# Splitting the attention operands of a three-stage layer into fp16 instead of fp32r parts, with power-of-two scales found on the chip

## The diff under test

All three-pass products of attention (v, dt, q, k, g, o and the scores) now take fp16 parts. So that fp16's range holds them, each weight matrix is multiplied by a power of two, derived on the chip: v, dt, k, q and o by sums of absolute values, g by its largest absolute value, gnorm by its largest. For this all of Wk, Wq, Wo and Wg (26 chunks of 1 MB) is streamed once more through three staging slots, ScalarE adds up 18 chunks and VectorE takes the maximum of 8; TensorE transposes the results and spreads them to all partitions, VectorE makes the scales. The activations carry a fixed 2^11. The scales are taken out again in instructions that existed (the Tanh's scale, the z part's scale, the addition to x, now with a multiplication, and dt). Splitting wg, wk and wo takes an additional pass of ScalarE in place (`scale_raw`); wq takes the scale in the copy itself. z has three slots instead of two for the DRAM trip with its blocks in a tile of their own, and five buffers instead of four. The orders of all engines in attention are new. Layer norm's semaphores are shared by the stages.

```diff
--- before.py
+++ after.py
...
-F32, F32R, F16 = mybir.dt.float32, mybir.dt.float32r, mybir.dt.float16
+F32, F16, I32 = mybir.dt.float32, mybir.dt.float16, mybir.dt.int32
...
-X_SCALE = 2048.0
+X_SCALE = 2.0 ** 11
+W_SCALE = 2.0 ** 14
...
+BACK = "k", "q", "o", "g", "n"
+STAGED = [("k", n) for n in range(2)] + [(name, n) for name in "qog" for n in range(KVH)]
+SUMMED = 2 + 2 * KVH
+SLOTS = 3
+IN_UP = 5 + SLOTS
...
+    def scale_raw(self, act, raw, name):
+
+        self.scalings += 1
+        act.activation(raw, raw, ACT.Copy, scale=self.of(name)).then_inc(self.scaled, 1)
+        act.wait_ge(self.scaled, self.scalings)
+
+    def load(self, sp, c):
+        name, n = STAGED[c]
+        if c >= SLOTS:
+            freed = c - SLOTS + 1
+            if freed <= SUMMED:
+                sp.wait_ge(self.chunk_summed, freed)
+            else:
+                sp.wait_ge(self.g_maxed, freed - SUMMED)
+        tile, w = self.stage[c % SLOTS], self.weights[name]
+        if name == "k":
+            sp.dma_start(tile[:, :].rearrange("p (g n) -> p g n", g=4),
+                         w[4 * n:4 * n + 4, :, :, :].rearrange("g p k e -> p g (k e)")).then_inc(self.chunk_loaded[c % SLOTS], 16)
+        elif name == "o":
+            sp.dma_start(tile[:, :], w[n, :, :, :].rearrange("p h e -> p (h e)")).then_inc(self.chunk_loaded[c % SLOTS], 16)
+        else:
+            sp.dma_start(tile[:, :], w[n, :, :, :].rearrange("p k e -> p (k e)")).then_inc(self.chunk_loaded[c % SLOTS], 16)
...
+    def sum_chunk(self, act, c):
+        act.wait_ge(self.chunk_loaded[c % SLOTS], 16 * (c // SLOTS + 1))
+        if c:
+            act.wait_ge(self.chunk_summed, c)
+        act.activation(self.junk[:, :], self.stage[c % SLOTS][:, :], ACT.Abs,
+                       accum_out=self.sums[:, c:c + 1]).then_inc(self.chunk_summed, 1)
+
+    def max_chunk(self, dve, n):
+        c = SUMMED + n
+        dve.wait_ge(self.chunk_loaded[c % SLOTS], 16 * (c // SLOTS + 1))
+        dve.reduce_max(self.g_max[:, n:n + 1], self.stage[c % SLOTS][:, :], AX,
+                       apply_absolute_value=True).then_inc(self.g_maxed, 1)
...
+    def gather_back(self, dve, gnorm):
+        top = self.top[1]
+        dve.wait_ge(self.chunk_summed, SUMMED)
+        dve.wait_ge(self.g_maxed, KVH)
+        dve.reduce_max(top[:, 0:1], self.sums[:, 0:2], AX).then_inc(self.top_ready, 1)
+        dve.reduce_max(top[:, 1:2], self.sums[:, 2:2 + KVH], AX).then_inc(self.top_ready, 1)
+        dve.reduce_max(top[:, 2:3], self.sums[:, 2 + KVH:SUMMED], AX).then_inc(self.top_ready, 1)
+        dve.reduce_max(top[:, 3:4], self.g_max[:, :], AX).then_inc(self.top_ready, 1)
+        dve.reduce_max(top[:, 4:5], gnorm, AX, apply_absolute_value=True).then_inc(self.top_ready, 1)
+
+    def turn(self, pe, b, bank):
+
+        n = (len(FRONT), len(BACK))[b]
+        pe.wait_ge(self.top_ready, (1, 1 + n)[b])
+        pe.transpose(bank[0:n, 0:P], self.top[b][:, :], self.ident[:, :]).then_inc(self.turned, 1)
+
+    def spread(self, pe, b, bank):
+
+        n = (len(FRONT), len(BACK))[b]
+        pe.wait_ge(self.diag_ready, b + 1)
+        pe.matmul(bank[:, P:P + n], self.ones[0:n, :], self.diag[0:n, 0:n], start=True,
+                  stop=True).then_inc(self.spread_done, 1)
+
+    def place_diagonal(self, dve, b, bank):
+        n = (len(FRONT), len(BACK))[b]
+        dve.wait_ge(self.turned, b + 1)
+        self.own(dve, dve.reduce_max(self.row[0:n, :], bank[0:n, 0:P], AX))
+        dve.tensor_scalar(self.diag[0:n, 0:n], self.ident[0:n, 0:n], self.row[0:n, 0:1], None,
+                          ALU.mult).then_inc(self.diag_ready, 1)
+
+    def powers(self, dve, b, bank):
+
+        n, p = (len(FRONT), len(BACK))[b], self.pow2[b]
+        dve.wait_ge(self.spread_done, b + 1)
+        self.own(dve, dve.tensor_scalar(p[:, :], bank[:, P:P + n], TINY, None, ALU.max))
+        self.own(dve, dve.tensor_scalar(p[:, :].bitcast(I32), p[:, :].bitcast(I32), EXPONENT, None, ALU.bitwise_and))
+        self.own(dve, dve.reciprocal(self.scale[b][:, :], p[:, :]))
+        self.own(dve, dve.tensor_scalar(self.scale[b][:, :], self.scale[b][:, :], W_SCALE, None, ALU.mult))
...
+    def back(self, dve, bank, gnorm):
+        self.powers(dve, 1, bank)
+        k, q, o, g, n = (self.pow2[1][:, j:j + 1] for j in range(len(BACK)))
+        self.own(dve, dve.tensor_scalar(self.half_inv_g[:, :], g, 0.5 / (X_SCALE * W_SCALE), None, ALU.mult))
+        self.own(dve, dve.tensor_scalar(self.score_gain[:, :], k, q, 1.0 / QK_BOUND ** 2, ALU.mult, ALU.mult))
+        self.own(dve, dve.tensor_scalar(self.inv_o[:, :], g, n, 1.0 / (Z_BOUND * W_SCALE), ALU.mult, ALU.mult))
+        self.own(dve, dve.tensor_scalar(self.inv_o[:, :], self.inv_o[:, :], o, None, ALU.mult))
+        self.own(dve, dve.reciprocal(self.z_gain[:, :], n))
+        dve.tensor_scalar(self.z_gain[:, :], self.z_gain[:, :], gnorm, Z_BOUND / (X_SCALE * W_SCALE), ALU.mult,
+                          ALU.mult).then_inc(self.ready, 1)
+
...
         def two(i, n, slots):
             copy_gate(n, slots[0], self.gate_bank[slots[0]])
+            if self.first:
+                self.bounds.sum_chunk(act, i // 2)
             copy_gate(n + 1, slots[1], self.gate_bank[slots[1]])
...
+        if not self.after:
+            self.tiles(pe, step)
+            return
         for t in range(NT):
-            self.after.rsqrt(pool, t)
+            step(t, t % 2)
+            if t == 1:
+                self.bounds.turn(pe, 0, self.up_bank[0])
+            elif t == 2:
+                self.bounds.spread(pe, 0, self.up_bank[0])
+
+    def down_scalar(self, act, between):
+        for t in range(NT):
+            if t:
+                self.after.hi(act, t - 1, 1 - t % 2)
+            between(t)
...
+            if m == 1:
+                for c in range(IN_UP):
+                    scales.load(sp, c)
...
+        for c in range(IN_UP, SUMMED + SLOTS):
+            scales.load(sp, c)
...
+            if SUMMED + SLOTS + n < len(STAGED):
+                scales.load(sp, SUMMED + SLOTS + n)
...
+        def between(t):
+            if t == NT - 4:
+                act.wait_ge(scales.ready, 1)
+                act.wait_ge(cleared, 1)
+                scales.scale_raw(act, win_raw[:, :, :], "dt")
+                act.activation(win_hi, win_raw[:, :, :], ACT.Copy).then_inc(split_hi, 1)
+                scales.scale_raw(act, wv_raw[:, 0, :], "v")
+                act.activation(wv_hi[:, 0, :], wv_raw[:, 0, :], ACT.Copy).then_inc(split_hi, 1)
+                for k in range(1, KT):
+                    act.activation(wv_hi[:, k, :], wv_raw[:, k, :], ACT.Copy, scale=scales.of("v")).then_inc(split_hi, 1)
+            else:
+                first, count = chunks_at[t]
+                for c in range(first, first + count):
+                    scales.sum_chunk(act, c)
+
+        ffn.down_scalar(act, between)
...
+                act.wait_ge(scales.ready, 2)
+                early.scalar(act, 0)
...
+        scales.max_chunk(dve, 0)
+        scales.max_chunk(dve, 1)
...
+        scales.max_chunk(dve, 2)
...
+        for n in range(3, KVH):
+            scales.max_chunk(dve, n)
+        dve.wait_ge(loaded["gnorm"], 16)
+        scales.gather_back(dve, gnorm[:, :])
...
+        scales.place_diagonal(dve, 1, banks["t"][0])
+        scales.back(dve, banks["t"][0], gnorm[:, 0:1])
+        dve.wait_ge(scales.ready, 2)
+        own(dve.tensor_scalar(dt_out, dt_out, scales.score_gain[:, 0:1], None, ALU.mult))
...
+            if n == 10:
+                scales.turn(pe, 1, banks["t"][0])
+            elif n == 11:
+                scales.spread(pe, 1, banks["t"][0])
...
 ORDER = {
     "tensor": steps(
-        "S1 G2 S2 Y0 S3 R7 S4 Y1 G3 R8 Y2 S5 R9 G4 Y3 O0 O1 S6 S7 G5 Y4 G6 G7 R0+ S8 S9 O2 Y5 R1+ S10 R2+ O3 "
-        "S11 Y6 R3+ O4 Y7 G0+ R4+ O5 R5+ O6 R6+ G1+ O7 S0+"),
+        "Y3 S8 G5 Y4 R0+ R1+ S9 S10 R2+ Y5 S11 G6 G7 R3+ Y6 R4+ O1 Y7 O2 R5+ G0+ G1+ R6+ R7+ O3 S0+ R8+ O4 "
+        "S1+ Y0+ S2+ O5 O6 Y1+ O7 S3+ G2+ S4+ S5+ R9+ G3+ G4+ Y2+ O0+ S6+ S7+"),
...
     "vector": steps(
-        "A6 P4 C7 Y1 Z1 A7 L6 P5 T0 L7 C8 G3 A8 T1 C9 G4 Y2 A9 L8 L9 Z2 X0 X1 P6 Y3 G5 Z3 P7 W1+ T2 G6 Y4 P8 "
-        "C0+ P9 Z4 T3 G7 X2 P10 C1+ Y5 A0+ Z5 A1+ T4 P11 L0+ X3 Y6 C2+ L1+ A2+ Z6 T5 X4 C3+ G0+ Y7 L2+ Z7 T6 "
-        "A3+ C4+ X5 L3+ A4+ C5+ X6 A5+ T7 L4+ L5+ G1+ X7 P0+ C6+ P1+ P2+ P3+ G2+ Y0+ Z0+"),
+        "Z1 X0 P6 G4 Y2 Z2 W1+ P7 P8 C0+ Y3 P9 Z3 A0+ T1 C1+ G5 A1+ L0+ Y4 P10 C2+ Z4 T2 L1+ A2+ G6 Y5 P11 G7 "
+        "X1 Y6 C3+ L2+ Z5 A3+ Z6 X2 C4+ T3 L3+ C5+ Y7 G0+ A4+ A5+ T4 Z7 L4+ L5+ C6+ G1+ P0+ X3 C7+ T5 A6+ T6 "
+        "P1+ X4 P2+ X5 Y0+ T7 L6+ X6 Z0+ A7+ X7 P3+ C8+ A8+ P4+ Y1+ G2+ P5+ L7+ T0+ C9+ G3+ A9+ L8+ L9+"),
...
-NZ = 2
+NZ = 3
+ZR = 5
...
-    wk_hi = sb("wk_hi", [P, KT, D], F32R)
-    w = {n: (sb(f"w{n}_hi", [P, KT, HALF], F32R), sb(f"w{n}_lo", [P, KT, HALF], F32R)) for n in "go"}
-
-    w["q"] = (place("wq_hi", [P, KT, HALF], F32R, Q), place("wq_lo", [P, KT, HALF], F32R, Q + 8 * KB))
```

(127 more changed lines are left out.)

194 lines of the change are left out of this document (125 added, 69 removed).

## The computation

```python
# B, S = 4, 256 (1024 tokens); HID = 512; 32 query heads, 8 key/value heads, D = 128, CHUNK = 128; FFN width 1376
x = x + 0.5 * ffn(layernorm(x))          # ternary weights: q = round(clip(w / (mean|w| + eps), -1, 1)) * mean|w|
x = x + attn(layernorm(x))
x = x + 0.5 * ffn(layernorm(x))

def attn(h):
    q, k, v = h @ Wq.T, h @ Wk.T, h @ Wv.T               # q, k get rotary embedding; k, v serve 4 query heads each
    dt = softplus(h @ Win.T + dt_bias);  g = -dt * exp(A_log_bias);  G = cumsum(g)   # by chunks of 128
    y = ((q k^T) * exp(G_i - G_j), causal) @ (v * dt)    # within a chunk, and from the state of the chunk before
    y = y / rms(y) * gnorm_w
    gate = h @ Wg.T
    return (y * gate * sigmoid(gate)) @ Wo.T

def ffn(h):
    return bitlinear(bitlinear(h, w_gate) * bitlinear(h, w_up), w_down)
```

## Baseline

| | before |
|---|---|
| median of 3 runs | 1040.98 us (1040.5 to 1043.75) |
| profiled execution: its own time, span | 1040.52 us, 1038.6 us |
| busy TensorE / VectorE / ScalarE / GpSimd | 99% / 66% / 54% / 42% |
| granted TensorE clock, mean | 0.998 |
| chain that ended last | PE 92%, DVE 3%, DMA 3%, issue 1% |
| TensorE's waits named in the trace, largest | 3.0 us for z_t_lo, 2.5 us at the start for ones |

### Profiler output for the unedited kernel

How to read it: one execution, slowest core, us unless ns; L and a number is a source line. 1 busy time by engine, 2 the same in 40 slices (tenths; PEclk the granted TensorE clock), 3 DMA queues, 4 the chain that set the end, 5 groups by cost and what they waited for, 6 DMA issues and landing times.

```text
span 1038.6 us, 16033 instructions
## 1 busy us (share of the span) xinstructions
PE 1024.6 (99%) x5042; PEld 777.4 (75%) x5042; DVE 690.1 (66%) x1579; ACT 561.2 (54%) x1476; POOL 437.4 (42%) x399
## 2 busy tenths in 40 slices
PE   8999999999999999999999999999999999999998
PEld 6444568888888888888888888888888888754444
DVE  6864632478868786876878678687778878844111
ACT  6644124575756656665665666566576656414310
POOL 1444100464544635454453655544455455214320
PEclk9999999999999999999999999999999999999999
DMA  9311043425424342442424244152423414510001
GB/s 375 166 69 66 1 152 89 150 44 170 116 68 152 102 136 70 151 132 51 163 91 143 61 153 142 42 175 84 139 88 126 142 49 149 172 42 1 0 21 61
DMA packets 82891, 111.76 MB, mean 108 GB/s; under 512 B 7265, under 2 KB 65377, under 8 KB 78721
## 3 DMA queue, kind: packets, MB, share of 16 engines
q1 hardware_dynamic: 82816, 110.85, 33.3%
HBM read 83.30 MB, written 27.53 MB: 107 GB/s over the span
## 4 chain that ended last, share of the span: by engine, by line
PE 92%; DVE 3%; DMA 3%; issue 1%; SPq 1%; ACT 0%; DVEq 0%; ACTq 0%
PE bank_u L1365 32%; PE bank_t L1365 20%; PE bank_g L1421 8%; PE bank_d L553 7%; PE bank_u L348 7%; PE bank_d L1365 6%; PE bank_g L348 5%; PE bank_g L856 4%; PE bank_d L348 1%; DMA raw<-in_w_gate 1%; DMA z_by_blocks<-z_blocks 1%; DMA z<-z_by_blocks 1%; DVE z_t_lo L1341 1%; PE bank_t L162 1%; PE bank_u L875 0%
## 5 line engine op out<-in xcount | busy, mean ns | idle before, releaser
L1200 POOL TENSOR_TENSOR rot_sin<-rot_sin,rotary_and_mask 128x512 f32<-128x512 f32 x80 | 110.5, 1381 | 123.4 <-ACT rot_sin L1234 123.4
L1311 DVE SCALAR_TENSOR_TENSOR prob<-bank_d,stats,prob 128x128 f32<-128x128 f32 x384 | 107.5, 343 | 37.3 <-PE bank_d L1365 23.8
L1365 PE MATMUL bank_u<-wo_hi,z_t_hi 128*128 128x512 f32 x256 | 101.8, 398 | 4.3 <-DVE z_t_lo L1341 3.0
L1341 DVE SCALAR_TENSOR_TENSOR z_t_lo<-z,gnorm,z_t_hi 128x128 fp32r<-128x128 f32 x256 | 92.4, 422 | 17.0 <-ACT z_t_hi L1278 16.9
L1365 PE MATMUL bank_u<-wg_hi,ax_hi 128*128 128x512 f32 x256 | 101.6, 397 | 0.0
L1365 PE MATMUL bank_t<-ax_hi,wq_hi 128*128 128x512 f32 x256 | 100.4, 392 | 0.2 <-DVE rot_cos L1295 0.2
L1365 PE MATMUL bank_u<-wo_lo,z_t_hi 128*128 128x512 f32 x256 | 100.4, 392 | 0.0
L1365 PE MATMUL bank_u<-wo_hi,z_t_lo 128*128 128x512 f32 x256 | 100.2, 392 | 0.0
L1365 PE MATMUL bank_u<-wg_lo,ax_hi 128*128 128x512 f32 x256 | 99.7, 390 | 0.0
L1365 PE MATMUL bank_u<-wg_hi,ax_lo 128*128 128x512 f32 x256 | 99.7, 389 | 0.0
L1365 PE MATMUL bank_t<-ax_lo,wq_hi 128*128 128x512 f32 x256 | 99.6, 389 | 0.0
(11 more groups left out here) (161 smaller groups left out, 2475.7 us busy)
## 6 DMA issues: line engine op xcount, KB each, us to landing
g_rows<-g_rows_dram SPq DMA_DIRECT2D x32, 512.0 KB, 5.9
z_by_blocks<-z_blocks SPq DMA_DIRECT2D x64, 256.0 KB, 2.2
z<-z_by_blocks SPq DMA_DIRECT2D x256, 64.0 KB, 2.1
raw_qo<-in_w_q SPq DMA_DIRECT2D x8, 1024.0 KB, 7.0
raw_g<-in_w_g SPq DMA_DIRECT2D x8, 1024.0 KB, 5.1
raw_qo<-in_w_o SPq DMA_DIRECT2D x8, 1024.0 KB, 5.1
ternary<-q SPq DMA_DIRECT2D x3, 1408.0 KB, 4.8
q<-ternary SPq DMA_DIRECT2D x3, 1408.0 KB, 6.9
```

What stands on the lines that cost most here:

```text
L1200: pool.tensor_tensor(rot_b[:, n % 2, :], rot_b[:, n % 2, :], sin, ALU.mult).then_inc(sin_done.sem, 1)
L1311: last = dve.scalar_tensor_tensor(out=p, in0=s_bank[n % 2][:, h * P:(h + 1) * P], scalar=dt(g, 2 * b + kc, h), in1=p, op0=ALU.mult, op1=AL ...
L1341: last = dve.scalar_tensor_tensor(out=head_columns(z_lo), in0=landed(n)[:, h, :, :], scalar=gnorm[:, 0:1], in1=head_columns(z_hi).bitcast( ...
L1365: last = pe.matmul(out, a(k)[i], b(k)[j], start=k == k_range[0] and n == 0, stop=k == k_range[-1] and n == 2)
```

## On the chip

Run time went down by 1.7%.

| | before | after |
|---|---|---|
| median | 1042.37 us (4 runs, 1040.5 to 1043.81) | 1023.81 us (4 runs, 1022.8 to 1025.49) |
| ratio | | 0.9825, 95% interval 0.98 to 0.9849 |
| profiled execution: its own time, span | 1040.52 us, 1038.6 us | 1025.49 us, 1023.6 us |
| granted TensorE clock, mean | 0.998 | 0.992 |
| chain that ended last | PE 92%, DVE 3%, DMA 3% | PE 88%, DVE 5%, DMA 3%, ACT 2% |

A forecast was written before the change was run, and what follows sets the result against it. The prediction took TensorE to bound the kernel, busy 99.94 of 100 us in mid-attention. From 1041 us it took 32.6 us for cheaper passes and added 6 us of waits: 1014 us, range 1005 to 1030.

The forecast's parts named there:

- the price of an fp16 pass: Attention's three-pass products: a 512-column pass falls from about 226.7 ns to the FFN's 215.9 ns, 10.9 ns saved each.
- 4.3 us of ScalarE work to each group: Attention groups: splitting g, o and k takes a further ScalarE pass each, at 1.92 us for 2048 columns.
- ScalarE near 71 and VectorE near 81 of 100 us: Shorter attention group: busy shares rise from 63 and 77 of 100 us, still under TensorE.
- the strongest way to the other side: Fuller VectorE and ScalarE queues cost TensorE 4.5 us a group, scale search some 10 us before: 1054 us; slower 0.07.
- 3 us for waits ahead of the groups and 3 us inside them: Charges for chunk loads, sums and dt chain keeping step with down and v projections, and for tighter engines in groups.
- The pitch's 32.6 us: Attention: 2992 passes (2784 in the groups, 192 for v, 16 for dt) at 10.9 ns saved each.

## Looking back

### Why the prediction was right in direction and too low in time

The forecast was 1014 us in a range of 1005 to 1030, with a chance of 0.90 for faster; measured were 1023.81 us, 1.75% less than before. Counted with a margin of 2% that is "same", to which the prediction gave 0.03.

**Main cause of the gain: the pitch of a matmul pass.** An fp32r pass of 512 columns cost 226.7 ns, an fp16 pass costs 215.8 ns, and TensorE was and is busy for all of the settled groups (99.94 and 100.00 of 100 us). The group period fell from 89.97 to 85.81 us: 348 passes at 10.9 ns are 3.8 us, and 0.4 us were waits. Six groups of that kind are 25.0 us. That it does not need the new orders shows in the run with fp16 parts, the orders and buffers of before, and the added ScalarE pass left out (its weights stay unscaled): 86.46 us a group, 3.5 of the 4.2 us. The prediction took the price of an fp16 pass from the FFN's matmuls in the trace of before; it was right to 0.1 ns.

**A step that was right only because of another part of the change.** The prediction added 4.3 us of ScalarE work to each group (4.7 measured), found ScalarE near 71 and VectorE near 81 of 100 us, and concluded that TensorE still sets the pace. The busy shares came out close to that (70.8 and 78.8), but the conclusion does not follow from them. With the orders and z buffers of before, the same fp16 kernel took 1046.0 us, 1.003 times the time before (1.0018 to 1.0043), at 89.47 us a group and with ScalarE at 69.9 of 100 us. The added pass (0.7, 2.0 and 2.0 us) stood in ScalarE's queue ahead of steps that z, the gated y on its trip through DRAM, waits for; without it the period was 86.46 us. So under the old orders the pass cost 3.0 us a group, not nothing. The third z slot and fifth buffer won back 1.6 us of it (87.91 us a group), and the new orders on top of them the other 2.1 us. The prediction had named 4.5 us of waits in each group as the strongest way to the other side; the fp16 kernel with the old orders came close to it, with 3.7 us.

**The step that failed: 3 us for waits ahead of the groups and 3 us inside them.** Inside the six settled groups there were none. Ahead of them the loss was some 25 us in the profiled execution:

- 5.5 us between the first down projection and the v projection (46.44 against 40.96 us);
- 6.3 us in the v projection (54.40 us, where 50.42 - 2.3 = 48.1 was due);
- 13.5 us in the first group (70.15 us for 56.1 us of matmuls, 14.1 over; before, 66.64 for 66.1, 0.6 over).

About 8 us came back that no term of the prediction stands for, which was luck: 0.4 us in each of six groups, and some 5.9 us in the last group and what follows it (465 passes at the new pitch against 432 at the old one are 2.5 us more, and the stretch became 3.4 us shorter). The pitch's 32.6 us, less 25.3, less 0.4 us by which the first down projection began later, plus 8.3 are 15.2 us; the two profiled executions differ by 1038.6 - 1023.6 = 15.0 us. The profiled execution after was the slowest of its four; the medians differ by 18.6.

Three parts of the loss were told apart, each by a run of its own:

1. In the new prologue GpSimd does the mask of the decay rows ahead of the first rotation. The rows come back from DRAM only after the last tile of v has been stored, so TensorE waited 4.9 us for the rotation and then began at half clock. With the mask put behind the first two rotations the kernel took 1017.02 us, 6.8 us less.
2. The split of wv needs its scale, so it moved from the start of the down projection to its tile 4, and VectorE's last lo part came behind the last tile's normalization. TensorE waited 4.2 us for it and then began at half clock. With the split one tile earlier on all three engines the kernel took 1019.88 us, 3.9 us less.
3. The search for the scales itself, with its chunks, sums and maxima, was the small part. With constants in its place the kernel took 1021.71 us, 2.1 us less; its ratio to before, 0.9802 (0.9782 to 0.9823), overlaps with that of the change as made, 0.9825 (0.98 to 0.9849). The v projection was 3.5 us shorter, 1.1 us of it a shorter run of slow passes at its start, and the waits on either side of it were as long.

In the stretch that each was made for, the three runs are 8.8, 4.4 and 3.5 us shorter, together 16.7 of the 25.3 us. The other 9 us or so were not taken apart; in the trace stand a wait of 2.3 us for z in the first group, with 1.6 us of slow passes behind it, and shorter ones for prob and for tiles of v. The three edits were not tried together.

**What the prediction did not price at all: the clock behind a wait.** Behind the 4.2 us wait 24 passes took 7.78 us in place of 5.18, behind the 4.9 us wait 36 passes took 10.48 us in place of 7.77, and 12 passes behind a 2.3 us wait took 4.20 us in place of 2.59: 6.9 us in all. The granted clock was 0.50 in the stretches behind the first two, the lower of its two levels (1.2 of 2.4 GHz), and 1.00 in the settled groups; over the 12 passes behind the third it was 0.64, with the first six starting 0.22 us apart and the later ones 0.43. The Trainium skill, TensorE: Matmul & The Clock Gate, section What's actually happening, says that the clock of the array is halved by a gate that looks at how busy it has been; the trace agrees, with 0.50 behind those waits and 1.00 in the settled groups. So here a wait of 4 to 5 us cost about 1.6 times its length. That is 7.6 us for the wait of 4.9 us; the run with the mask moved, in which that wait and its slow passes are gone, took 6.8 us less.

### What to carry to other kernels

Price a new operand type by a pitch that the same trace shows elsewhere: here it was right to a tenth of a nanosecond. But an engine at 70% is not free when it works through a fixed order: where an added step stands ahead of a step that the bounding engine waits for, it is paid for (3.0 of its 4.7 us a group here), until the order or the buffering moves it out of that chain. A reordering that fits the steady state has to be read a second time at its start, step by step, for a queue whose first entry waits for a transfer; a wait of TensorE at that place cost more than half as much again in clock here.

### What the hardware showed that was not expected

A VectorE instruction took four and a half times its usual time while GpSimd worked beside it. In the timeline after (start, duration, engine, line, operation):

```profile
133.26 0.43 POOL L892 TENSOR_TENSOR win<-win_raw,win 128x128 f16<-128x128 f32 x1
...
133.56 2.50 DVE L160 TENSOR_SCALAR xn_attn<-x,mean_var,rstd 128x512 f32<-128x512 f32 x1
133.64 2.13 POOL L893 TENSOR_TENSOR wv_lo<-wv_raw,wv_hi 128x1024 f16<-128x1024 f32 x1
...
139.79 0.55 DVE L160 TENSOR_SCALAR xn_attn<-x,mean_var,rstd 128x512 f32<-128x512 f32 x1 [0.36 <-POOL rstd L153]
```

The same normalization takes 0.55 us one tile later. The slow one began while GpSimd was busy with `win`, and it ended 0.3 us after GpSimd's subtraction of wv_lo (133.64 + 2.13 = 135.77, and 133.56 + 2.50 = 136.06). These 1.95 us lie in the chain to the 4.2 us wait for wv_lo. With the split one tile earlier the slow normalization moved with it, from tile 5 to tile 4, and tile 5 took 0.55 us; the timeline of that run:

```profile
129.80 2.52 DVE L160 TENSOR_SCALAR xn_attn<-x,mean_var,rstd 128x512 f32<-128x512 f32 x1
129.90 2.13 POOL L893 TENSOR_TENSOR wv_lo<-wv_raw,wv_hi 128x1024 f16<-128x1024 f32 x1
```

The Trainium skill, SBUF — State Buffer, section SBUF: two separate sides, says that VectorE (in some modes) and GpSimd take one pair of ports in turn, each for a whole instruction; the trace agrees, with 2.50 us beside GpSimd and 0.55 us alone. No row shows in which mode VectorE worked, and no run moved GpSimd's instruction without ScalarE's split, so that the ports are the cause is argued and not shown.

The second surprise is the weight load. In the groups TensorE's weight loads were busy for 84.65 of 100 us with fp32r and are for 52.41 of 100 us with fp16, but the pitch fell by only 5%. TensorE's matmuls were busy for 99.94 and 100.00 of the same 100 us, so the loads ran beside the matmuls before, too. Where the 5% come from no run shows.
